# A four-network graph kernel on one core: boundary sums written by a plain scatter, basis matrices loaded and split beside it, node weights loaded inside the main block

## The chip, the cores and the metric

The kernel runs on one core of a Trainium2 chip. The metric is the device time of one execution in microseconds. A profile of one execution is read beside three timed runs.

## The reference

Four graph networks are applied one after the other to x (18,870 nodes of 256 floats), each on the layer-normalised and rectified x, and each result is added to x. There are 9,435 edges.

```python
# net 0, four layers          h = layer_norm(x) @ conv_w[i];  agg = segment_sum(h[src] * w, dst);  x = x + relu(agg + conv_b[i])
#        then                 x @ post_w + post_b
# net 1                       msg = w * (x @ W_eff.T)[src], small messages set to zero;  out = segment_sum(msg, dst) + b
# net 2, two layers (_rgcn_layer)
hsrc, coef = h[src], comp[etypes]                  # basis: 10 matrices of 256 x 256
for b in range(10):
    msg = msg + coef[:, b:b + 1] * (hsrc @ basis[b])
agg = segment_sum(msg * enorm, dst);  h = relu(agg + bias + h @ loop_w)
# then h + h_init, layer norm with ln_g and ln_b
# net 3                       relu(x[src] + x[dst] + edge_attr), summed by src and by dst; two matmuls with batch norm
```

## The kernel before, in words

Everything is float32. Nodes lie in 148 tiles of 128 rows, edges, sorted by destination, in 74 chunks of 128 (`NC`). Loops over nodes take four tiles a step (37 steps), loops over edges two chunks a step (37 steps).

The program is a row of stages. Each is an `nc.Block()`, in which every engine runs its own list of instructions and waits by semaphores; at the end of a block all engines meet at a barrier, and then `Mem.zero` clears the semaphores of the stage. Nothing of a later block is started before the barrier of the earlier one. So the work between two main loops lies open in the time, whatever it is. The stages around the change are `l0_layers` (net 0's layers), `nodes_l0` (its last matmul over all nodes), `l1_weights`, `l1_edges` with `sum_edges` (net 1), `l2_edges` for layer 1 and layer 2 (net 2's edges), `nodes_l2` (net 2's nodes), `l3_edges` and `nodes_l3` (net 3).

An edge stage sums the messages of each destination within a chunk by a matmul with a 0/1 matrix (`C.same_d`), and writes the rows of a chunk to a table in HBM. A destination whose edges lie across a chunk's end has only part of its sum there. `carry_over` mends this after the loop, in a block of its own: SP reads the last row of each chunk (`tail`, 74 rows of 1 KB, L690), VectorE takes the bias off (L697), TensorE brings each to the chunk in which the sum goes on (L704), VectorE copies the result (`more`, L699), and GpSimd scatters it into the table by an indirect DMA that adds to what lies there (L709). GpSimd waits for its landing, and the block ends. `carry_over` is called five times: after net 1, after both relational layers, and twice in net 3 (`l3c`, `l3sc`).

`load_all` (L716) is a block too: SP issues loads and waits for all. It stands before `nodes_l0` (biases of three layers, then `W` and `b` of the stage), between them a block in which VectorE makes index tables `map3` and `fix3`; in each `l2_edges` it loads the ten basis matrices, 128 partitions of 20 rows of 1 KB in two halves (`raw`), and before `nodes_l2` two weights and two rows. After the load in `l2_edges` another block, `split_in_two` (L1033), makes of every matrix two float32r parts on VectorE: `high`, a rounded copy (L1040), and `low`, the rest (L1042), so that three matmuls give a product of full precision.

In `l2_edges` the order in each step is written out by `run_steps` and `walk` with lags: GpSimd gathers rows of `node_sums` (L1514), joins them to the resident `XS`, fetches `comp`; TensorE turns and multiplies (L1581, 60 matmuls of 512 columns a step); VectorE weighs the products into `M` (L1679). GpSimd's ring of gathered rows is two steps deep in layer 1 and four in layer 2. `nodes_l2` starts with eight gathers of 3 KB rows on GpSimd and a join (L1775).

## Time and profile before

| | |
|---|---|
| three timed runs, median | 4695.76 us (4693.11 to 4702.72) |
| the profiled execution | 4687.59 us |
| its span, first to last instruction | 4686.1 us |
| mean granted TensorE clock | 0.858 |
| busy PE / VectorE / ScalarE / GpSimd | 77% / 60% / 36% / 43% |
| DMA, mean | 115 GB/s |

No engine is busy through the whole span, since each stage has its own limit. The shares above do not tell what a stretch between two loops costs; for this a timeline of the stretch is read, in which each row has the time at which the engine had been idle in brackets, with what ended it.

### The profile page before, as it was taken

What the parts mean: (1) busy time and instruction counts of PE and PEld (TensorE: products, weight loads), DVE (VectorE), ACT (ScalarE), POOL (GpSimd) and SP (SyncE); (2) the same over time, 40 slices, a digit from 0 to 9 for tenths busy, and PEclk for the clock granted to TensorE, in tenths of its full rate; (3) what the DMA queues carried; (4) which work ended last, traced back from release to release, by engine and by line L of the source; (5) the groups of instructions that cost most, each with busy time, mean ns of one, the idle gap of its engine ahead of it and who ended that gap; (6) DMA issues with size and microseconds to landing.
All of it is one profiled execution on the core that took longest, in us unless ns stands there. A gap on an engine that the chain in (4) does not pass through costs nothing. (4 is left out here: it accounts for less than half of the span.)

```text
span 4686.1 us, 64167 instructions
## 1 busy us (share of the span) xinstructions
PE 3598.1 (77%) x17336; PEld 2831.8 (60%) x17336; DVE 2788.7 (60%) x7595; ACT 1681.1 (36%) x3980; POOL 2001.1 (43%) x1837
## 2 busy tenths in 40 slices
PE   2565898878878399999599995999322537699985
PEld 1454566647766288888488884777211335578874
DVE  5446776657766377676466664888444435545553
ACT  0232643337768222221011112555343023345553
POOL 0562465547755255553233325776476634400000
PEclk5896999987779799999799997999655777899995
DMA  7103454446642322221111115665354756600019
GB/s 292 64 4 57 125 146 129 127 131 176 186 124 90 107 61 69 65 66 51 58 37 37 36 29 190 225 225 184 117 168 153 249 144 186 177 0 0 0 45 286
DMA packets 425784, 541.07 MB, mean 115 GB/s; under 512 B 72747, under 2 KB 367606, under 8 KB 425468
## 3 DMA queue, kind: packets, MB, share of 16 engines
q1 hardware_dynamic: 346077, 323.32, 21.4%
q0 software_dynamic: 79520, 215.56, 17.0%
q8 instruction: 80, 1.31, 0.1%
q14 instruction: 107, 0.88, 0.1%
HBM read 322.97 MB, written 215.73 MB: 115 GB/s over the span
## 5 line engine op out<-in xcount | busy, mean ns | idle before, releaser
L1679 DVE SCALAR_TENSOR_TENSOR l2e_M<-psum,coef,l2e_M 128x256 f32<-128x256 f32 x1332 | 581.1, 479 | 283.5 <-PE psum L1581 257.5
L1581 PE MATMUL psum<-l2e_Bhigh,l2e_gThigh 128*128 128x512 f32 x1480 | 581.0, 393 | 10.1 <-DVE l2e_M L1679 10.1
L1581 PE MATMUL psum<-l2e_Blow,l2e_gThigh 128*128 128x512 f32 x1480 | 577.7, 390 | 0.0
L1581 PE MATMUL psum<-l2e_Bhigh,l2e_gTlow 128*128 128x512 f32 x1480 | 577.1, 390 | 0.0
L1613 ACT ACTIVATE l2e_gThigh<-psum 128x512 fp32r<-128x512 f32 x74 | 44.2, 598 | 897.8 <-PE psum L1557 897.8
L1542 POOL TENSOR_TENSOR l2e_Mlow<-l2e_M,l2e_Mhigh 128x512 fp32r<-128x512 f32 x74 | 95.5, 1290 | 629.0 <-ACT l2e_Mhigh L1630 629.0
L1005 PE MATMUL psum<-l_W,l_aggT 128*128 128x256 f32 x1184 | 325.7, 398 | 0.0
L1581 PEld LDWEIGHTS psum<-l2e_Bhigh,l2e_gThigh 128*128 128x128 f32 x1480 | 278.8, 188 | 68.5 <-DVE l2e_M L1679 12.6
L1581 PEld LDWEIGHTS psum<-l2e_Bhigh,l2e_gTlow 128*128 128x128 f32 x1480 | 278.4, 188 | 58.5
L1581 PEld LDWEIGHTS psum<-l2e_Blow,l2e_gThigh 128*128 128x128 f32 x1480 | 278.6, 188 | 55.5
L872 POOL DMA_INDIRECT l_G<-sums,sorted_rec x222 | 239.8, 1080 | 142.7 <-PE psum L992 94.5
L2158 PE MATMUL psum<-ne_H 128*128 128x257 f32 x592 | 180.9, 472 | 132.1 <-DVE ne_H L2141 131.4
L1964 PE MATMUL psum<-l_M,l_seg 128*128 128x256 f32 x148 | 76.3, 672 | 231.5 <-ACT l_seg L1952 231.5
L2158 PEld LDWEIGHTS psum<-ne_H 128*128 128x128 f32 x592 | 139.2, 241 | 168.2 <-DVE ne_H L2141 100.2
L1005 PEld LDWEIGHTS psum<-l_W,l_aggT 128*128 128x128 f32 x1184 | 205.0, 193 | 34.7 <-issue 0.7
L449 DVE BATCH_NORM_STATS2 l_n_st<-l_G 128x6 f32<-128x256 f32 x370 | 135.6, 417 | 151.5 <-DMA l_G<-x,sorted_rec 138.3
L1068 POOL DMA_INDIRECT ne_Gd<-sums,slot_of x148 | 139.9, 946 | 189.5 <-DVE ne_H L2141 133.7
L1090 PE MATMUL psum<-na_W,na_yT 128*128 128x256 f32 x592 | 184.2, 479 | 38.4 <-ACT na_yT L1191 38.4
L1964 PEld LDWEIGHTS psum<-l_M,l_seg 128*128 128x128 f32 x148 | 43.4, 324 | 264.1 <-ACT l_seg L1952 153.0
L1090 PEld LDWEIGHTS psum<-na_W,na_yT 128*128 128x128 f32 x592 | 142.9, 248 | 67.6 <-ACT na_yT L1191 28.3
L1901 POOL DMA_INDIRECT l_G<-x,sorted_rec x148 | 148.4, 1003 | 80.7 <-issue 44.8
L1514 POOL DMA_INDIRECT l2e_G<-node_sums,map x148 | 140.8, 951 | 94.3 <-POOLq L1036 55.3
(440 smaller groups left out, 9289.4 us busy)
## 6 DMA issues: line engine op xcount, KB each, us to landing
sums<-R SPq DMA_DIRECT2D x148, 256.0 KB
node_sums<-zero SPq DMA_DIRECT2D x1, 18944.0 KB
dense_sums<-zero SPq DMA_DIRECT2D x1, 18944.0 KB
na_X<-in_x SPq DMA_DIRECT2D x37, 512.0 KB, 4.9
x<-na_X SPq DMA_DIRECT2D x37, 512.0 KB, 3.6
node_sums<-l2e_res SPq DMA_DIRECT2D x74, 256.0 KB, 2.2
nd_X<-x SPq DMA_DIRECT2D x37, 512.0 KB, 3.4
x<-nd_X SPq DMA_DIRECT2D x37, 512.0 KB, 3.3
```

What stands on the lines that cost most here:

```text
L449: nc.vector.bn_stats(self.st[:, par, k, :], tile[:, k, :]).then_inc(self.sampled, 1)
L872: nc.gpsimd.indirect_dma_start(out=G[:, g % 4, j, :], out_offset=None, in_=tables[i - 1] if i else A["x"], in_offset=bass.IndirectOffsetOn ...
L1005: nc.tensor.matmul(out, aggT[:, g % 2, 2 * j + h, :], W[:, i % 2, h, :], start=h == 0, stop=False)
L1068: nc.gpsimd.indirect_dma_start(out=G[:, r, j, :], out_offset=None, in_=table, in_offset=bass.IndirectOffsetOnAxis(ap=slot_of[:, s * KT + j ...
L1090: ins = nc.tensor.matmul(C.bank[banks + k // 2][:, (k % 2) * D:(k % 2 + 1) * D], xT[:, h, k * P:(k + 1) * P], W[:, h, :], start=h == 0, st ...
L1514: nc.gpsimd.indirect_dma_start(out=G[:, par, j, :], out_offset=None, in_=flat, in_offset=bass.IndirectOffsetOnAxis(ap=C.map3[layer - 1][:, ...
L1542: nc.gpsimd.tensor_tensor(Mp[1][:, par, :, :], M[:, par, :, :], Mp[0][:, par, :, :], ALU.subtract).then_inc(mlow, 1)
L1581: ins = nc.tensor.matmul(C.bank[1 + (i + 2 * par) % 4][:, :], gT[x][:, par, 2 * j + h, :], B[y][:, h, 2 * p:2 * p + 2, :].rearrange("p b d ...
L1679: ins = nc.vector.scalar_tensor_tensor(out=out, in0=bank, scalar=c, in1=out, op0=ALU.mult, op1=ALU.add)
L1901: nc.gpsimd.indirect_dma_start(out=G[:, r, f * KC + j, :], out_offset=None, in_=x3, in_offset=edge_index(C, s * KC + j, field)).then_inc(g ...
L1964: ins = nc.tensor.matmul(C.bank[par][:, j * D:(j + 1) * D], seg[:, par, j, :], M[:, r, j, :], start=True, stop=True)
L2158: nc.tensor.matmul(C.bank[h][:, 0:D + 1], H[:, r, k, h * P:(h + 1) * P], H[:, r, k, :], start=first(s, 1) and k == 0, stop=last_step(s, n) ...
```

## The change

In `carry_over` the first row of each chunk (`head`) is read too, by a second DMA. VectorE adds it to the brought sum as it takes that from PSUM, and the scatter writes whole rows without adding. The function takes two further things. `split` is a list of (whole, high, low): ScalarE makes each `high` as its rows have landed (`raw`), VectorE makes each `low` after its own two steps. `late` is called on SP behind the three small DMAs.

`load_all` and `split_in_two` are gone from `l2_edges`. One half of the basis matrices has a tile of its own (`raw[0]`), which lives through nets 1 and 2. Its rows for layer 1 are issued by SP at the start of `l1_edges` (`early`), with the 256 KB of `l2_lw1`; its rows for layer 2 at the start of `l2_edges` of layer 1. The other half is issued in `carry_over` by `late`, each time. `high` and `low` are held in one pair of tiles for both layers.

`nodes_l0` and `nodes_l2` issue their weights in their own block, ahead of the first rows of x, and the engines that use them wait for them. The three biases are loaded in `nodes_l0`; the index tables are made at the end of VectorE's list in `l0_layers`.

```diff
-def carry_over(nc, C, tag, k, table, bias, flat=None, fix=None):
+def carry_over(nc, C, tag, k, table, bias, flat=None, fix=None, split=(), raw=(), late=None):
...
+        ends = table[0:EP, :].rearrange("(c p) d -> p c d", p=P)
...
-                sp.dma_start(tail[0:NC, :], table[0:EP, :].rearrange("(c p) d -> p c d", p=P)[P - 1]).then_inc(read, 16)
+                sp.dma_start(tail[0:NC, :], ends[P - 1]).then_inc(read, 16)
+                sp.dma_start(head[0:NC, :], ends[0]).then_inc(read, 16)
                 sp.dma_start(table[ZROW:ZROW + 1, :], bias[0:1, :]).then_inc(zero, 16)
+                if late:
+                    late(sp)
                 sp.wait_ge(zero, 16)
 
             @block.vector
             def _(dve):
-                dve.wait_ge(read, 16)
+                dve.wait_ge(read, 32)
                 nc.vector.tensor_tensor(tail[0:NC, :], tail[0:NC, :], bias[0:NC, :], ALU.subtract).then_inc(plain, 1)
                 dve.wait_ge(summed, 1)
-                nc.vector.tensor_copy(more[0:NC, :], C.bank[0][0:NC, 0:D]).then_inc(copied, 1)
+                nc.vector.tensor_tensor(more[0:NC, :], C.bank[0][0:NC, 0:D], head[0:NC, :], ALU.add).then_inc(copied, 1)
+                for i, (whole, high, low) in enumerate(split):
+                    dve.wait_ge(rounded, i + 1)
+                    nc.vector.tensor_tensor(low, whole, high, ALU.subtract).then_inc(cut, 1)
+
+            @block.scalar
+            def _(act):
+                for (whole, high, low), here in zip(split, raw):
+                    act.wait_ge(*here)
+                    nc.scalar.activation(high, whole, ACT.Copy).then_inc(rounded, 1)
...
-                                             in_=more[0:NC, :], in_offset=None, compute_op=ALU.add).then_inc(added, 16)
-                pool.wait_ge(added, 16)
+                                             in_=more[0:NC, :], in_offset=None).then_inc(put, 16)
+                pool.wait_ge(put, 16)
...
-def nodes_l0(nc, C, A, total, x1):
+def nodes_l0(nc, C, A, total, x1, biases):
...
-        load_all(nc, C, "na", [(W[:, :, :], A["l0_pw"].rearrange("(h p) d -> p h d", p=P)), (b[:, :], A["l0_pb"].broadcast_to([P, D]))])
...
+                sp.dma_start(W[:, :, :], A["l0_pw"].rearrange("(h p) d -> p h d", p=P)).then_inc(ready, 16)
+                sp.dma_start(b[:, :], A["l0_pb"].broadcast_to([P, D])).then_inc(ready, 16)
+                for j, name in enumerate(("l1_b", "l2_bias1", "l2_bias2")):
+                    sp.dma_start(biases[:, j, :], A[name].broadcast_to([P, D])).then_inc(later, 16)
                 run_steps(sp, n, [(0, load), (4, lambda s, r: keep_x.put(sp, s, r, summed, x1, X1[:, r % 2, :, :]))], 4)
...
         with nc.Block() as block:                       # l1_edges
+            @block.sync
+            def _(sp):
+                early(sp)
...
-        with ExitStack() as load:                       # l2_edges
-            raw = Mem(nc, load).sb(f"{tag}_raw", [P, 2, NB, D])
-            rawL = Mem(nc, load).sb(f"{tag}_rawL", [P, 2, D])
-            load_all(nc, C, tag, [(raw[:, h, :, :], A[f"l2_basis{layer}"][:, h * P:(h + 1) * P, :].rearrange("b p d -> p b d")) for h in range(2)] +
-                     ([(rawL[:, :, :], A["l2_lw1"].rearrange("(h p) d -> p h d", p=P))] if head else []))
-            split_in_two(nc, Mem(nc, load), f"{tag}_B", [(raw[:, h, :, :], B[0][:, h, :, :], B[1][:, h, :, :]) for h in range(2)] +
...
             @block.sync
             def _(sp):
+                if early:
+                    early(sp)
...
-        load_all(nc, C, "nd", [(W1[:, :, :], A["l2_lw1"].rearrange("(h p) d -> p h d", p=P)),
...
+                for tile, name in ((W1, "l2_lw1"), (W2, "l2_lw2")):
+                    sp.dma_start(tile[:, :, :], A[name].rearrange("(h p) d -> p h d", p=P)).then_inc(ready, 16)
+                for tile, name in ((g, "l2_g"), (b, "l2_b")):
+                    sp.dma_start(tile[:, :], A[name].broadcast_to([P, D])).then_inc(ready, 16)
...
+            def basis_rows(sp, layer, h):
+                sp.dma_start(raw[h][:, :, :], A[f"l2_basis{layer}"][:, h * P:(h + 1) * P, :].rearrange("b p d -> p b d")).then_inc(raw_in[h], 16)
+
+            def first_rows(sp):
+                sp.dma_start(rawL[:, :, :], A["l2_lw1"].rearrange("(h p) d -> p h d", p=P)).then_inc(rawL_in, 16)
+                basis_rows(sp, 1, 0)
...
+            def carry_and_split(tag, layer, loop):
+                with ExitStack() as half:
+                    raw[1:] = [Mem(nc, half).sb(f"l2_raw1_{layer}", [P, 10, D])]
+                    carry_over(nc, C, tag, 0, sums[:, layer - 1, :], biases[:, layer - 1, :], flat, C.fix3[layer - 1],
+                               loop + [(raw[h][:, :, :], B[0][:, h, :, :], B[1][:, h, :, :]) for h in range(2)],
+                               [(rawL_in, 16)][:len(loop)] + [(raw_in[h], 16 * layer) for h in range(2)], lambda sp: basis_rows(sp, layer, 1))
+            carry_and_split("l1", 1, [(rawL[:, :, :], L[0][:, :, :], L[1][:, :, :])])
+            l2_edges(nc, C, A, 1, XS, sums, biases[:, 1, :], B, L, attr_d, lambda sp: basis_rows(sp, 2, 0))
+            carry_and_split("l2c1", 2, [])
+            l2_edges(nc, C, A, 2, XS, sums, biases[:, 2, :], B, None)
+        carry_over(nc, C, "l2c2", 0, sums[:, 2, :], biases[:, 2, :], flat, C.fix3[2])
```

SP's list between `l0_layers` and the first rows of x in `nodes_l0`, before (a branch marks the end or the start of a block, the row `ISA` clears semaphores):

```order
L723 DMA layer_bias<-in_l_b 128x256
L723 DMA layer_bias<-in_l_bias 128x256 x2
L719 UNCONDITIONAL_BRANCH
L118 ISA
L720 UNCONDITIONAL_BRANCH
L723 DMA na_W<-in_l_pw 128x2x256
L723 DMA na_b<-in_l_pb 128x256
L719 UNCONDITIONAL_BRANCH
L118 ISA
L1117 UNCONDITIONAL_BRANCH
L1122 DMA na_X<-in_x 128x4x256 x5
```

and now:

```order
L118 ISA x2
L1141 UNCONDITIONAL_BRANCH
L1147 DMA na_W<-in_l_pw 128x2x256
L1148 DMA na_b<-in_l_pb 128x256
L1150 DMA layer_bias<-in_l_b 128x256
L1150 DMA layer_bias<-in_l_bias 128x256 x2
L1146 DMA na_X<-in_x 128x4x256 x5
```

The five small loads stand in front of the first `na_X`, with no block's end between them.

VectorE's list after the last evacuation of net 1 (`l1s_res`), before; `l_tail` and `l_more` are the tiles of `carry_over`, `l2e_raw` the basis matrices, `l2e_rawL` the 256 KB of `l2_lw1`:

```order
L697 TENSOR_TENSOR l_tail<-l_tail,layer_bias 74x256
L699 COPY l_more<-psum 74x256
L687 UNCONDITIONAL_BRANCH
L1037 UNCONDITIONAL_BRANCH
L1040 CAST l2e_Bhigh<-l2e_raw 128x2560
L1042 TENSOR_TENSOR l2e_Blow<-l2e_raw,l2e_Bhigh 128x2560
L1040 CAST l2e_Bhigh<-l2e_raw 128x2560
L1042 TENSOR_TENSOR l2e_Blow<-l2e_raw,l2e_Bhigh 128x2560
L1040 CAST l2e_Lhigh<-l2e_rawL 128x512
L1042 TENSOR_TENSOR l2e_Llow<-l2e_rawL,l2e_Lhigh 128x512
L1036 UNCONDITIONAL_BRANCH
L1636 UNCONDITIONAL_BRANCH
```

and now, in one block, without the three roundings, which ScalarE does:

```order
L702 TENSOR_TENSOR l_tail<-l_tail,layer_bias 74x256
L704 TENSOR_TENSOR l_more<-psum,l_head 74x256
L707 TENSOR_TENSOR l_Llow<-l_rawL,l_Lhigh 128x512
L707 TENSOR_TENSOR l_Blow<-l_raw,l_Bhigh 128x2560
L707 TENSOR_TENSOR l_Blow<-l_raw_1,l_Bhigh 128x2560
L689 UNCONDITIONAL_BRANCH
L1667 UNCONDITIONAL_BRANCH
L449 BN_STATS l2e_n_st<-XS 128x6 x2
```

SP's list at the same place, before:

```order
L690 DMA l_tail<-node_sums 74x256
L691 DMA node_sums<-layer_bias 1x256
L687 UNCONDITIONAL_BRANCH
L118 ISA x3
L720 UNCONDITIONAL_BRANCH
L723 DMA l2e_raw<-in_l_basis 128x10x256 x2
L723 DMA l2e_rawL<-in_l_lw 128x2x256
```

and now, to the first stores of the relational layer:

```order
L692 DMA l_tail<-node_sums 74x256
L693 DMA l_head<-node_sums 74x256
L694 DMA node_sums<-layer_bias 1x256
L2483 DMA l_raw_1<-in_l_basis 128x10x256
L689 UNCONDITIONAL_BRANCH
L118 ISA
L1725 UNCONDITIONAL_BRANCH
L2483 DMA l_raw<-in_l_basis 128x10x256
L1736 DMA attr_d<-attr_rows 128x2x256
L1732 DMA node_sums<-l2e_res 128x2x256
```

`l_raw_1` is the half that `late` issues, and the `l_raw` behind it the half for layer 2. The half for layer 1 has moved up to the start of `l1_edges`.

## Rows read from the trace of the kernel before

**Rows 1.** Windows: us; busy PE, PEld, DVE, ACT, POOL; clock, DMA share, GB/s.

```profile
1583.26:1606.39 23.13, 0.00 (x0) 0.00 (x0) 9.58 (x6) 0.00 (x0) 0.00 (x0) 0.50 0.39 126
...
2271.00:2827.00 556.00, 541.71 (x2516) 452.36 (x2516) 366.52 (x814) 58.16 (x148) 166.41 (x148) 0.98 0.12 35
```

**Rows 2.** Timeline, `l0_layers` to `nodes_l0`: start, duration, operation [idle before, releaser].

```profile
1020.69 1.38 POOL L878 DMA_INDIRECT sums<-l_fix,fix_row  x1 [19.81 <-DVE l_fix L943]
1032.00 0.36 SPq L723 DMA_DIRECT2D layer_bias<-in_l_b  x1
...
1038.70 0.38 SPq L723 DMA_DIRECT2D na_W<-in_l_pw  x1
...
1042.61 13.18 SPq L1122 DMA_DIRECT2D na_X<-in_x  x5
1043.23 0.97 POOL L1068 DMA_INDIRECT na_G<-sums,slot_of  x1 [21.16 <-POOLq L719]
...
1046.85 1.41 DVE L449 BATCH_NORM_STATS2 na_n_st<-na_X 128x6 f32<-128x256 f32 x4 [8.41 <-DMA na_X<-in_x]
...
1054.02 2.47 DVE L1150 TENSOR_TENSOR na_Y<-na_Y,na_G 128x1024 f32<-128x1024 f32 x1 [1.91 <-DMA na_G<-sums,slot_of]
1055.55 1.77 POOL L1068 DMA_INDIRECT na_G<-sums,slot_of  x1 [0.16 <-issue]
```

**Rows 3.** Timeline, end of layer 1 to the first relational layer.

```profile
1569.58 0.28 SPq L690 DMA_DIRECT2D l_tail<-node_sums  x1
...
1572.99 0.42 DVE L697 TENSOR_TENSOR l_tail<-l_tail,layer_bias 74x256 f32<-74x256 f32 x1 [6.36 <-DMA l_tail<-node_sums]
...
1575.36 2.33 POOL L709 DMA_INDIRECT node_sums<-l_more,fix  x1 [87.90 <-DVEq L687]
1584.05 1.17 SPq L723 DMA_DIRECT2D l2e_raw<-in_l_basis  x2
...
1597.27 2.83 DVE L1042 TENSOR_TENSOR l2e_Blow<-l2e_raw,l2e_Bhigh 128x2560 fp32r<-128x2560 f32 x1
...
1604.73 0.69 DVE L1042 TENSOR_TENSOR l2e_Llow<-l2e_rawL,l2e_Lhigh 128x512 fp32r<-128x512 f32 x1
1606.39 0.99 POOL L1514 DMA_INDIRECT l2e_G<-node_sums,map  x1 [28.70 <-POOLq L1036]
```

**Rows 4.** Timeline, between the two relational layers.

```profile
2251.53 1.10 SPq L723 DMA_DIRECT2D l2e_raw<-in_l_basis  x2
...
2271.35 1.00 POOL L1514 DMA_INDIRECT l2e_G<-node_sums,map  x1 [26.59 <-POOLq L1036]
```

**Rows 5.** Timeline, second relational layer to `nodes_l2`.

```profile
2844.34 0.92 SPq L723 DMA_DIRECT2D nd_W<-in_l_lw  x2
...
2849.71 0.93 SPq L1751 DMA_DIRECT2D nd_X<-x  x2
2850.35 0.98 POOL L1766 DMA_INDIRECT nd_G<-node_sums,slot_of  x1 [12.48 <-POOLq L719]
...
2860.64 2.33 POOL L1775 TENSOR_TENSOR nd_X<-nd_X,nd_G 128x1024 f32<-128x1024 f32 x1 [0.50 <-DMA nd_G<-node_sums,slot_of]
```

**Rows 6.** DMA view: queue, count, KB each, median us to landing.

```profile
Wt<-in_l_wt SPq DMA_DIRECT2D x1, 256.0 KB, 2.7
...
sums<-l_fix,fix_row POOLq DMA_INDIRECT x4, 4.6
...
node_sums<-l_more,fix POOLq DMA_INDIRECT x1, 7.9
```

**Rows 7.** Tile view of `l2e_raw`, last line: four loads of 1,280 KB.

```profile
DMA to landing us min/median/max: 6.1/7.9/9.7
```

**Rows 8.** Timeline, one ACT copy of 128x1024.

```profile
1058.55 1.02 ACT L1191 ACTIVATE na_yT<-psum 128x1024 f32<-128x1024 f32 x1 [4.34 <-PE psum L1082]
```

**Rows 9.** Timeline, the same PE matmul early and later in the second relational layer.

```profile
2283.76 0.63 PE L1581 MATMUL psum<-l2e_Blow,l2e_gThigh 128*128 128x512 f32 x1
...
2290.16 0.39 PE L1581 MATMUL psum<-l2e_Blow,l2e_gThigh 128*128 128x512 f32 x1
```

More of the change, by code:

```diff
@@ L1267, in _, with l1_edges @@
                     nc.tensor.matmul(C.bank[0][:, 0:1], C.ones[:, :], cs[:, h:h + 1], start=h == 0, stop=h == 1).then_inc(t, 1)
-def l1_edges(nc, C, A, x1, XS, sums, bias, Wt):
+def l1_edges(nc, C, A, x1, XS, sums, bias, Wt, early):
     n = EDGE_STEPS
@@ L1454, in _, with l2_edges @@
                 all_landed(sp, stored, n)
-def l2_edges(nc, C, A, layer, XS, sums, bias, attr_d=None):
+def l2_edges(nc, C, A, layer, XS, sums, bias, B, L, attr_d=None, early=None):
     n = EDGE_STEPS
```

77 lines of the change are left out of this document (41 added, 36 removed).

## The prediction, as it was put on record

> **What bounds the kernel now.** I read the windows by stage first, to see that the main loops are busy: the second relational layer keeps TensorE at work for 541.7 of 556 us at a granted clock of 0.98, while the 23.1 us between its predecessor's block of loads and first gather hold nothing but six VectorE instructions (9.6 us) and no TensorE at all [rows 1]. The change touches no instruction inside a main loop. So the question is only how long the seams between the loops are, and what of them stays. For this I read the timelines of the seams, and in each the time of SP's first load, of the last landing, and of GpSimd's first gather in the next loop, since that gather starts the next chain. The reader is to see in them that each seam is a plain sum: nothing else runs beside it [rows 2 to 5]. Then the DMA view, for how long a scatter with and without adding takes to land [rows 6], and the tile view of the basis rows [rows 7].
>
> All times here are of the profiled execution, 4687.6 us. The median of the timed runs is 4695.8, 8.2 us more. I make the sum against the first and put the saving on the second, since the changed kernel will be timed the same way.
>
> **The carry block alone** (five times). The scatter-add takes 7.9 us from issue to landing; the plain scatter of the same 74 rows at the end of each layer of net 0 takes 4.6 [rows 6]. That is 3.3 less. Against it stands the `head` read. VectorE starts 3.41 us after the issue of `tail`, alone in the queue [rows 3]. The second read is issued 0.3 us later, which is the least that it costs; at most it costs as much again as the moving of the first. I take the 256 KB load, 2.7 us to landing [rows 6], as a transfer that is mostly fixed cost: tail's 74 KB then have at most some 1.5 us of moving in them. I take 0.7 between 0.3 and 1.5, nearer to the low end, as both are small. The addition from PSUM stands where the copy stood, at the same size; zero. Net gain 2.6 for each carry block with nothing beside it (three: after the second relational layer, `l3c`, `l3sc`).
>
> The tail read is slow for its size. By the Trainium skill (DMA: Bandwidth & Descriptors, "Why a DMA increments its semaphore by 16 and not by 1") a transfer goes over the largest number of engines up to 16 that divides its outer dimension, two for 74 rows, and the lowest-numbered ones; head would queue behind tail on the same two. The trace's 3.41 us against 2.7 for a load three times as large leans that way. By the rule head costs the upper bound, 1.5, and the five blocks together 4 us more than I count.
>
> **Net 1 to the first relational layer.** Before: first basis load issued 1584.05, first gather 1606.39, so 22.3 us of load, split and block ends [rows 3]. Now both halves are split inside the carry block. What ends last there? ScalarE copies 1,024 columns in 1.02 us [rows 8], so 2,560 in at most 2.6. The half that `late` issues goes out about 1 us behind `tail`, near 1570.6, and lands 6.1 us later (the shortest of the four [rows 7], the one with nothing ahead) at 1576.7; its `high` is there at 1579.3. VectorE ends `more` at 1575.75 (0.7 later than before), then 0.69 + 2.83 with small gaps to 1579.35, and the last subtraction to 1582.2 [rows 3]. The scatter is triggered at 1576.1, while VectorE is in a subtraction with both inputs in SBUF. In `nodes_l0` such an overlap held GpSimd: an indirect DMA begun at 1055.55 under VectorE's addition of 1054.02 to 1056.49 took 1.77 us, where the others take 0.97 [rows 2]. I let the scatter wait for the end of the first long subtraction, 3.3 us, and get in while VectorE changes over to the next. Then it lands at 1579.35 + 4.6 = 1583.95, later than the split's end, and it ends the block. The gather follows 1.0 us behind (as 1605.42 to 1606.39 now), at 1585.0. Saved: 1606.4 - 1585.0 = 21.4. Bounds: the scatter not held at all, the split ends it at 1582.2, saved 23.2; the scatter held behind all three subtractions, saved 18.6.
>
> By the Trainium skill (SBUF — State Buffer, "Who interferes with whom") a VectorE instruction with two SBUF inputs blocks a GpSimd instruction that reads SBUF, while the same section infers that descriptor generation, which needs the write side, is not held by it. By the first half the sum is as here; by the second it is 1.8 us better here and 1.9 at the next seam. The trace's 1.77 us speaks for the first.
>
> **Between the relational layers.** 2251.53 to 2271.35 is 19.8 us [rows 4]. Plus 3.3 for the scatter, minus 0.7 for head, minus 2.5 for being held (one long subtraction, already begun), minus 0.2 because GpSimd's first instruction comes that much behind SP's: 19.7. Bounds 16.5 and 21.6, as above.
>
> **The early half.** It is issued at the start of `l1_edges` (with 256 KB more) and of the first relational loop, beside the first gathers. Those of net 1 are waited for, but its loop has GpSimd four steps ahead and catches up; I count 0.5 lost, between 0 and 2.5. In the relational loop nothing is ahead: GpSimd's ring is two steps and the first join waits for the first two gathers. 1,280 KB take 6.1 us alone [rows 7], 256 KB, as much as the first pair of gathers, 2.7 [rows 6]. If the gathers' packets wait for the load they land up to 3.4 late, if they take turns about 1. I take 2.0, between 0 and 5.
>
> **`l0_layers` to `nodes_l0`.** From the first bias load at 1032.00 to the first x rows at 1042.61 there are 10.6 us, two load blocks and the block of index tables [rows 2]. The tables now stand in VectorE's list behind the last `l_fix`, beside the scatter of 1020.69 with its 4.6 us; their 1 us is hidden. If that cover were gone it would cost that 1 us. The five small loads stay ahead of x and their issue takes 2.1 us. Another 1.0 goes for their 0.77 MB, which delay the rows: two loads of 1.28 MB land at 6.1 and 9.7 us, so 1.28 MB take 3.6 us and 0.77 MB 2.2, mostly while they are still being issued. Saved 7.4; bounds 5 (this stage starts against the DMA engines: VectorE waits for the sums until 1054.02, 11 us after the first gather) and 10.6. The gap before, from the landing at 1025.3 to 1032.0, I leave as it is.
>
> **Into `nodes_l2`.** From the first weight load at 2844.34 to the first x rows at 2849.71 there are 5.4 us [rows 5], which go. GpSimd's first join at 2860.64 had waited only 0.5 us for its rows: eight gathers set it, and they move forward with the block. 0.77 MB now run beside them; up to 3 us lost, I take 1.5. VectorE's and TensorE's waits for the weights end long before, as their first work comes 12 us in. With the carry block: 2.6 + 5.4 - 1.5 = 6.5; bounds 4 and 8.5.
>
> **Sum.** 7.4 - 0.5 + 21.4 - 2.0 + 19.7 + 6.5 + 2 x 2.6 = 57.7 us. 4687.6 - 57.7 = 4629.9 for a profiled execution, 4695.8 - 57.7 = 4638 for the median. The bounds of all terms together give 40 to 70 less; they will not all fall on one side, and 48 to 67 is the forecast's own range.
>
> **Rivals.**
> - *The gathers start earlier but the loops do not.* If the starts of `nodes_l0` and `nodes_l2` wait for the DMA engines, and the first relational loop too, the terms 7.4, 5.4 and 2.0 come to about 3, 1 and -5, so 46 us saved, 4650. For it: VectorE's 1.91 us wait for gathered rows [rows 2]. Against: the join that waited 0.5 us [rows 5].
> - *The split becomes the bound of the carry blocks.* VectorE holds GpSimd through all its subtractions, or the late half lands at 9.7 us instead of 6.1. Then 18.6 and 16.5 instead of 21.4 and 19.7, and with head at 1.5 another 4 us: saved 47.7, 4648.
> - *The plain scatter is no cheaper* in these places, so the change does not do what it says there: the 4.6 us may belong to a table that no one reads meanwhile. Then 3.3 go from five blocks, 16.5 us: saved 41, 4655.
> - *Better than forecast:* no hold, loads that take turns, head at 0.3: 1.8 + 1.9 + 2 + 1 + 2 = 8.7 more, 4629.
> - *Slower than before.* One mechanism can eat 58 us: TensorE's granted clock in the relational loops. The same matmul takes 0.63 us at the lower level (clock 0.5, 1.2 GHz, after a seam without TensorE work) and 0.39 at the upper [rows 9]. 37 steps x 60 x 2 layers, 4,440 of these matmuls, stand in the two loops; 240 more of them at the lower level, 5%, cost 58 us and the change is even. The clock is low after idle seams, and these become shorter, so the row speaks against it; at 10% it would be 4695.8 - 57.7 + 107 = 4745.
>
> **How the numbers follow.** Forecast (48 to 67 us saved) 0.60; starts that do not pass on 0.13; split as bound 0.08; scatter no cheaper 0.05; better 0.10; slower 0.03; no change for a reason that I do not see 0.01. What a measurement can tell from no change is 0.2%, 9.4 us. All but the last two cases lie beyond it: faster 0.96, same 0.01, slower 0.03. The range goes from the better case, with the timed runs' own 5 us of spread, to the first three rivals: 4620 to 4656.
>
> **What would show each step.** The five scatters: landing 4.6 us, not 7.9, but with a longer GpSimd row in the two blocks that split. VectorE's first step in the carry blocks 3.4 to 5 us after the issue of `tail`. Between the carry block's last landing and the next gather 1 us. First gather of the relational layers 21 and 20 us nearer to `l_tail`'s issue than the 36.8 us of net 1 [rows 3]. The first x rows of `nodes_l0` 2.2 us behind the first small load, and its first sums-addition 7 us nearer. The main loops as long as before, within 1 us each; if one of them is longer or its clock lower, the forecast is wrong by that, whatever the seams do.

## The result, and the profile after

Timed on one chip, the changed kernel takes 4650.8 us (median of 4 runs, 4646.7 to 4653.7) and the kernel before 4694.4. The ratio is 0.9904, with a 95% interval of 0.9887 to 0.9921: faster by 44 us, between 37 and 53. A second series in the experiments gave 0.9902 (0.9887 to 0.9918). The forecast was 4638 us, 58 us less; the value lies in the range of 4620 to 4656, and the gain is three quarters of what was forecast. It is below the 48 to 67 us of the forecast's own case; the range holds it only since it takes in the three rivals below.

The profiled executions have spans of 4686.1 and 4645.1 us, 41.0 less. The seams of the kernel before, in [rows 2 to 5], can be followed one by one in the kernel after. These are rows of its timeline; the columns are those of [rows 2].

`l0_layers` to `nodes_l0`, after:

```profile
1032.13 0.39 SPq L1147 DMA_DIRECT2D na_W<-in_l_pw  x1
...
1032.64 0.98 POOL L1092 DMA_INDIRECT na_G<-sums,slot_of  x1 [10.45 <-POOLq L872]
...
1033.54 0.97 SPq L1150 DMA_DIRECT2D layer_bias<-in_l_bias  x2
...
1045.60 1.41 DVE L449 BATCH_NORM_STATS2 na_n_st<-na_X 128x6 f32<-128x256 f32 x4 [13.24 <-DMA na_X<-in_x]
...
1052.34 1.41 DVE L449 BATCH_NORM_STATS2 na_n_st<-na_X 128x6 f32<-128x256 f32 x4 [4.18 <-DMA na_X<-in_x]
...
1054.82 1.23 DVE L1183 TENSOR_TENSOR na_Y<-na_Y,na_G 128x1024 f32<-128x1024 f32 x1
```

The block starts 10.5 us sooner than the first x load of before (1042.61 in [rows 2]), but the first x rows are used only 1.25 us sooner and the first sum comes 0.8 later. Both waits are for `na_X`: x stands behind five small loads.

How much of the start is kept is less sure. The executions below whose `nodes_l0` is that of the changed kernel, this one among them, are nine. In all of them the first statistics come 12.6 to 13.6 us after the block's first load and the first sum 22.0 to 23.0, but from that load to `tail` of net 1 they take 530.0 to 534.8 us (534.61 here). The kernel before, of which there is one trace, took 537.6 from its first bias load. So the saving up to `tail` lies between 2.8 and 7.5 us by the execution, and this one is near the least.

Net 1 to the first relational layer, after:

```profile
1566.74 0.28 SPq L692 DMA_DIRECT2D l_tail<-node_sums  x1
1567.08 0.32 SPq L693 DMA_DIRECT2D l_head<-node_sums  x1
...
1572.94 0.42 DVE L702 TENSOR_TENSOR l_tail<-l_tail,layer_bias 74x256 f32<-74x256 f32 x1 [9.00 <-DMA l_head<-node_sums]
...
1575.32 4.27 POOL L723 DMA_INDIRECT node_sums<-l_more,fix  x1 [89.76 <-DVE l_more L704]
1575.53 2.81 DVE L707 TENSOR_TENSOR l_Blow<-l_raw,l_Bhigh 128x2560 fp32r<-128x2560 f32 x1
1576.43 2.34 ACT L713 ACTIVATE l_Bhigh<-l_raw 128x2560 fp32r<-128x2560 f32 x1 [7.01 <-DMA l_raw<-in_l_basis]
1578.80 2.83 DVE L707 TENSOR_TENSOR l_Blow<-l_raw,l_Bhigh 128x2560 fp32r<-128x2560 f32 x1 [0.46 <-ACT l_Bhigh L713]
1584.42 0.98 POOL L1545 DMA_INDIRECT l2e_G<-node_sums,map  x1 [4.83 <-POOLq L689]
1590.82 1.26 POOL L1568 TENSOR_TENSOR XS<-XS,l2e_G 128x512 f32<-128x512 f32 x1 [1.66 <-DMA l2e_G<-node_sums,map]
```

From the issue of `tail` to the first gather it is 17.68 us in place of 36.81 [rows 3]. VectorE starts 6.20 us after `tail` where it was 3.41, and the row names `l_head` as what it waited for. The scatter's row is 4.27 us long. The first join comes 6.40 us after the gather. Before it was 4.78, from the gather at 1606.39 [rows 3] to this row of the kernel before:

```profile
1611.17 1.27 POOL L1537 TENSOR_TENSOR XS<-XS,l2e_G 128x512 f32<-128x512 f32 x1
```

Into `nodes_l2`, and then the carry block `l3c`, after:

```profile
2790.10 0.28 SPq L692 DMA_DIRECT2D l2c_tail<-node_sums  x1
...
2804.15 0.99 POOL L1802 DMA_INDIRECT nd_G<-node_sums,slot_of  x1 [5.02 <-POOLq L689]
...
2818.28 2.33 POOL L1811 TENSOR_TENSOR nd_X<-nd_X,nd_G 128x1024 f32<-128x1024 f32 x1 [4.38 <-DMA nd_X<-x]
...
3582.32 0.28 SPq L692 DMA_DIRECT2D l3c_tail<-sums  x1
3582.66 0.32 SPq L693 DMA_DIRECT2D l3c_head<-sums  x1
...
3587.56 0.42 DVE L702 TENSOR_TENSOR l3c_tail<-l3c_tail,layer_bias 74x256 f32<-74x256 f32 x1 [10.22 <-DMA l3c_head<-sums]
...
3589.93 1.35 POOL L723 DMA_INDIRECT sums<-l3c_more,fix_row  x1 [12.48 <-DVEq L689]
3596.01 1.92 SPq L2052 DMA_DIRECT2D l3s_M<-by_src  x4
```

The gather of `nodes_l2` starts 46.2 us sooner than in [rows 5], the join only 42.4. The join now waits 4.38 us, for x rows. The same block `l3c` in the kernel before:

```profile
3624.82 0.28 SPq L690 DMA_DIRECT2D l3c_tail<-sums  x1
...
3628.43 0.42 DVE L697 TENSOR_TENSOR l3c_tail<-l3c_tail,layer_bias 74x256 f32<-74x256 f32 x1 [8.95 <-DMA l3c_tail<-sums]
...
3630.80 2.33 POOL L709 DMA_INDIRECT sums<-l3c_more,fix_row  x1 [11.17 <-DVEq L687]
...
3639.72 0.41 SPq L2010 DMA_DIRECT2D l3s_M<-by_src  x1
```

Nothing but the carry block lies between `tail` and the next load here: 14.90 us before, 13.69 after. The scatter's part got 2.8 us shorter (from its issue to the next load 8.92 and 6.08), and VectorE's start 1.6 us later (3.61 and 5.24 after `tail`).

Seam by seam, each as the difference of two distances in the traces:

| place, from / to | before | after | saved | forecast |
|---|---|---|---|---|
| start of the trace to `tail` of net 1 (`nodes_l0` and the early half beside it) | 1569.58 | 1566.74 | 2.8 | 6.9 |
| `tail` to first gather, first relational layer | 36.81 | 17.68 | 19.1 | 21.4 |
| that gather to the next `tail` (early half beside it) | 630.22 | 631.32 | -1.1 | -2.0 |
| `tail` to first gather, second relational layer | 34.74 | 16.96 | 17.8 | 19.7 |
| that gather to the next `tail` | 558.41 | 557.40 | 1.0 | 0 |
| `tail` to first join of `nodes_l2` | 30.88 | 28.18 | 2.7 | 6.5 |
| that join to `tail` of `l3c` | 764.18 | 764.04 | 0.1 | 0 |
| block `l3c` | 14.90 | 13.69 | 1.2 | 2.6 |
| `l3s`, to the next `tail` | 115.92 | 117.18 | -1.3 | 0 |
| block `l3sc` | 14.44 | 13.11 | 1.3 | 2.6 |
| from there to the end | 916.0 | 918.8 | -2.8 | 0 |
| sum | | | 41.0 | 57.7 |

The last loops hold the same work in both, and a second profile of the changed kernel put 912.2 in the last line; so 3 us either way are what two executions differ by, and more in `nodes_l0`, as said. The windows of the second relational layer's loop say that the granted clock did not move; in the first it is 0.98 in both kernels, too. Columns as in [rows 1]; the kernel before first, then after:

```profile
2271.35:2829.76 558.41, 541.71 (x2516) 452.36 (x2516) 366.52 (x814) 58.16 (x148) 166.41 (x148) 0.98 0.12 35
```

```profile
2232.70:2790.10 557.40, 540.57 (x2516) 451.88 (x2516) 366.32 (x814) 58.21 (x148) 166.64 (x148) 0.98 0.12 35
```

Leaving out what the loops differ by, the seams saved 44 us of 57.7. What is missing is, in this pair of traces, in three kinds of places: `nodes_l0` (4.1), the five reads of `head` (6.9 together, by VectorE's starts against the 0.7 each of the forecast) and the start of `nodes_l2` (2.3). With another execution the 4.1 could be nothing; the late start of `nodes_l0` is in all of them. What makes each late was then tried.

### The profile page after: what moved, and what is told of

It reads as the page before. It is cut to its first block and busy times, and to the rows that moved or that the text cites. A ratio compares the mean times of both kernels' runs of the same rounds, so it can differ in the third digit from the quotient of the medians.

```text
span 4645.1 us, 64076 instructions
## 1 busy us (share of the span) xinstructions
PE 3600.5 (78%) x17336; PEld 2834.2 (61%) x17336; DVE 2777.5 (60%) x7590; ACT 1691.4 (36%) x3985; POOL 1999.2 (43%) x1837
## 5 line engine op out<-in xcount | busy, mean ns | idle before, releaser
L1612 PE MATMUL psum<-l_Bhigh,l2e_gThigh 128*128 128x512 f32 x1480 | 581.0, 393 | 9.0 <-DVE l2e_M L1710 9.0
L1612 PE MATMUL psum<-l_Blow,l2e_gThigh 128*128 128x512 f32 x1480 | 577.2, 390 | 0.0
L1612 PE MATMUL psum<-l_Bhigh,l2e_gTlow 128*128 128x512 f32 x1480 | 576.7, 390 | 0.0
L1612 PEld LDWEIGHTS psum<-l_Bhigh,l2e_gThigh 128*128 128x128 f32 x1480 | 278.7, 188 | 67.1 <-DVE l2e_M L1710 11.5
L1612 PEld LDWEIGHTS psum<-l_Bhigh,l2e_gTlow 128*128 128x128 f32 x1480 | 278.3, 188 | 58.5
L1612 PEld LDWEIGHTS psum<-l_Blow,l2e_gThigh 128*128 128x128 f32 x1480 | 278.6, 188 | 55.2
L1016 PE MATMUL psum<-l_seg,l_G 128*128 128x128 f32 x888 | 134.1, 296 | 46.7 <-ACT l_seg L983 46.7
```

What stands on the lines that cost most here:

```text
L1016: ins = nc.tensor.matmul(C.bank[g % 2][:, q * P:(q + 1) * P], x, seg[:, g % 2, j, :], start=True, stop=True)
L1612: ins = nc.tensor.matmul(C.bank[1 + (i + 2 * par) % 4][:, :], gT[x][:, par, 2 * j + h, :], B[y][:, h, 2 * p:2 * p + 2, :].rearrange("p b d ...
```

## The experiments

The edits are to the changed kernel, unless said. "Ratio" is against the kernel before, with its 95% interval. Most effects are of 1 to 10 us in 4650, so the verdict of an experiment is read from its trace, which is of one execution. Distances within a seam repeat within some 0.7 us where the code is the same, whole loops differ by 3 us and more.

### Why the read of `head` costs 2 us and not 0.7

**Another queue for `head`.**

```diff
-                sp.dma_start(head[0:NC, :], ends[0]).then_inc(read, 16)
...
             def _(act):
+                act.dma_start(head[0:NC, :], ends[0]).then_inc(read, 16)
```

> The changed kernel, with one edit in the five carry blocks: `head` is read through ScalarE's DMA queue, `tail` still through SyncE's. In the changed kernel VectorE starts 5.2 us after the issue of `tail` where no big load stands behind (`l3c`, `l3sc`) and 6.2 and 5.9 where one does; before it was 3.4. Theory 1 (both reads of 74 rows are served by the same two DMA engines, one after the other): the queue doesn't matter, VectorE still starts 5.0 to 5.3 us after `tail` in `l3c` and `l3sc`, and near 6 in the two others. Theory 2 (a second transfer in one queue costs some 1.9 us of its own, whatever it moves): with a queue for each, 3.4 to 3.8 us in `l3c` and `l3sc`, so 1.5 us less in each of the five blocks, some 8 us in all.

Ratio 0.989 (0.987 to 0.991). In `l3c`:

```profile
3581.42 0.28 SPq L692 DMA_DIRECT2D l3c_tail<-sums  x1
3581.43 0.26 ACTq L710 DMA_DIRECT2D l3c_head<-sums  x1
...
3586.90 0.42 DVE L701 TENSOR_TENSOR l3c_tail<-l3c_tail,layer_bias 74x256 f32<-74x256 f32 x1 [10.61 <-DMA l3c_head<-sums]
```

Issued at the same instant from two queues, the two reads are both there 5.48 us later, no sooner than from one queue (5.24). `l3sc` gave 5.22. So the queue is not the cause, and theory 2 falls.

**64 and 10 rows.**

```diff
-                sp.dma_start(tail[0:NC, :], ends[P - 1]).then_inc(read, 16)
-                sp.dma_start(head[0:NC, :], ends[0]).then_inc(read, 16)
+                for part in (slice(0, 64), slice(64, NC)):
+                    sp.dma_start(tail[part, :], ends[P - 1][part]).then_inc(read, 16)
+                for part in (slice(0, 64), slice(64, NC)):
+                    sp.dma_start(head[part, :], ends[0][part]).then_inc(read, 16)
...
-                dve.wait_ge(read, 32)
+                dve.wait_ge(read, 64)
```

> The changed kernel, with one edit in the five carry blocks: `tail` and `head` are each read as 64 rows and then 10 rows, four transfers on SyncE's queue in place of two. Theory 1 (a read of 74 rows is served by two DMA engines only, and that is what makes it slow): 64 and 10 rows are spread over many, each lands some 2.2 us after its issue, the last is issued 1.1 us after the first, so VectorE starts 3.3 to 3.8 us after the first issue in `l3c` and `l3sc` (5.2 now), and at most 4.5 in the two blocks with the big load behind (6.2 and 5.9 now). Theory 2 (each transfer in the queue costs some 1.9 us of its own): 3.4 + 3 x 1.9 = 9 us in all five.

Ratio 0.9872 (0.9852 to 0.9892). In `l3c`, and at the end of net 1:

```profile
3577.53 1.08 SPq L693 DMA_DIRECT2D l3c_tail<-sums  x2
3578.66 1.03 SPq L695 DMA_DIRECT2D l3c_head<-sums  x2
3580.95 0.42 DVE L704 TENSOR_TENSOR l3c_tail<-l3c_tail,layer_bias 74x256 f32<-74x256 f32 x1 [8.41 <-DMA l3c_head<-sums]
...
1562.81 1.13 SPq L693 DMA_DIRECT2D l_tail<-node_sums  x2
...
1566.20 0.42 DVE L704 TENSOR_TENSOR l_tail<-l_tail,layer_bias 74x256 f32<-74x256 f32 x1 [6.20 <-DMA l_head<-node_sums]
```

Four transfers with the same bytes are there 3.39 to 3.55 us after the first issue in all five blocks (3.42 and 3.39 here), where two took 5.2 to 6.2, and one alone 3.4. Twice as many transfers in the queue, and sooner. That is as theory 1 has it, and 5 us from theory 2. The Trainium skill (DMA: Bandwidth & Descriptors, "Why a DMA increments its semaphore by 16 and not by 1") has the rule: the outer dimension of 74 rows allows two engines, 64 rows sixteen. No row here shows which engine moved what; the times fit the rule.

There was one more effect, unforeseen: the late half of the basis rows, behind them in the queue, was used 8.6 us after its issue in the changed kernel (1567.80 to 1576.43) and is used after 6.0 here (1565.35 to 1571.34). The narrow reads delay what comes behind them, too. With `tail` alone ahead, as in "adding put back" below, it is 6.8 and 6.9 us in the two places. Part of the 2.6 us is only the later issue, 2.5 us after `tail` in place of 1.1: counted from `tail`, the half is used after 8.5 us in place of 9.7.

### Whether the subtraction holds the scatter

**Subtractions ahead of the carry.**

```diff
+                def lows(some):
+                    for i in some:
+                        whole, high, low = split[i]
+                        dve.wait_ge(rounded, i + 1)
+                        nc.vector.tensor_tensor(low, whole, high, ALU.subtract).then_inc(cut, 1)
+                lows(range(len(split) - 1))
                 dve.wait_ge(read, 32)
                 nc.vector.tensor_tensor(tail[0:NC, :], tail[0:NC, :], bias[0:NC, :], ALU.subtract).then_inc(plain, 1)
...
-                for i, (whole, high, low) in enumerate(split):
-                    dve.wait_ge(rounded, i + 1)
-                    nc.vector.tensor_tensor(low, whole, high, ALU.subtract).then_inc(cut, 1)
+                lows(range(max(len(split) - 1, 0), len(split)))
```

> The changed kernel, with one edit in the two carry blocks that split: VectorE does every subtraction but the last ahead of the carry (it sits idle there until 1572.94, and the `high` of the first half is ready at 1569.4), so no subtraction runs when the scatter is triggered. Theory 1 (the subtraction, with both inputs in SBUF, holds GpSimd's scatter): the scatter's row goes from 4.27 and 3.68 us to the 1.37 of the third block, it lands 4.6 us after its issue in place of 7.9, and the block then ends with the last subtraction at about 1581.6: first gather of the first relational layer 16.0 us after the issue of `tail` (17.7 now), of the second 15.7 (17.0 now). 3 us in all. Rival (the row is long because the 1.28 MB load is moving then): row stays at 3.5 to 4.3, gathers where they are, within 0.3.

Ratio 0.989 (0.9873 to 0.9906).

```profile
1567.47 2.82 DVE L705 TENSOR_TENSOR l_Blow<-l_raw,l_Bhigh 128x2560 fp32r<-128x2560 f32 x1 [1.53 <-ACT l_Bhigh L717]
...
1573.20 1.37 POOL L727 DMA_INDIRECT node_sums<-l_more,fix  x1 [89.67 <-DVE l_more L710]
1574.34 2.34 ACT L717 ACTIVATE l_Bhigh<-l_raw 128x2560 fp32r<-128x2560 f32 x1 [6.90 <-DMA l_raw<-in_l_basis]
1576.70 2.83 DVE L705 TENSOR_TENSOR l_Blow<-l_raw,l_Bhigh 128x2560 fp32r<-128x2560 f32 x1 [3.81 <-ACT l_Bhigh L717]
1580.48 0.98 POOL L1549 DMA_INDIRECT l2e_G<-node_sums,map  x1 [5.91 <-POOLq L689]
```

The row is 1.37 us, the scatter lands 4.9 us after its issue, and the last subtraction ends the block: gathers at 15.72 and 15.89 us after `tail`, as theory 1 had it. The load of 1.28 MB is still moving at 1573.20, so it is not what made the row long. ScalarE's copies are not either: in the repaired carry block below one of them starts with the scatter, and the row keeps its length.

```profile
1570.96 1.27 ACT L719 ACTIVATE l_Bhigh<-l_raw 128x1280 fp32r<-128x1280 f32 x1 [4.03 <-DMA l_raw<-in_l_basis]
1570.98 1.37 POOL L729 DMA_INDIRECT node_sums<-l_more,fix  x1 [88.39 <-DVE l_more L712]
```

In the changed kernel the row ends 1.25 us after the end of the long subtraction (1578.34 to 1579.59), in the next seam 1.26 us. That is near a row's usual length, as if it had begun when VectorE let go.

**Adding put back.** The carry blocks as before the change (adding scatter, no `head`), everything else as changed.

> The changed kernel with the carry blocks' scatter turned back: it adds into the table again, `head` is not read, `more` is copied from PSUM; splits and early loads stay as in the changed kernel. This measures the first part of the change by itself. Theory 1 (adding costs 3.2 us more at the DMA, the read of `head` 1.9): the three blocks without a split are 1.2 to 1.3 us longer (14.9 and 14.4 from `tail` to the next load after `l3c` and `l3sc`); in the two that split the trigger comes 2.7 us sooner and is held by the subtractions all the same, gather at 16.5 to 17.5 us after `tail` (17.7 and 17.0 now), so there the plain scatter brings under 1 us. In all 3 to 5 us slower than the changed kernel, which the time can hardly show. Rival (the plain scatter brings what the 7.9 and 4.6 us say, 3.3 in each block): 20 us or more to the next gather in the two, and 17 after `l3c`.

4648.6 us beside 4642.9 for the changed kernel on the same chip; ratio 0.9912 (0.9893 to 0.993).

```profile
1572.86 5.23 POOL L722 DMA_INDIRECT node_sums<-l_more,fix  x1 [87.59 <-DVE l_more L703]
...
1584.93 0.99 POOL L1544 DMA_INDIRECT l2e_G<-node_sums,map  x1 [6.84 <-POOLq L689]
```

Blocks `l3c` and `l3sc` take 15.07 and 14.30 us, and the gathers come 18.39 and 18.04 after `tail`. Against the changed kernel's profile of the same series (17.24 and 16.68) the plain scatter, with the read of `head` that it needs, brings 1.2 and 1.4 us there, and 1.5, 1.3 and 1.1 in the blocks without a split. So it brings 6.4 us in the five (5.6 by the medians, less than these can tell), and the rival with 3.3 in each is out. This also says where the gain comes from: of the 44 us some 6 are the scatter's, and the rest is that the loads and splits no longer stand by themselves. The expectation of 16.5 to 17.5 was 0.9 and 0.5 too low for the two gathers: the adding scatter's row is longer when it is held too, 5.23 us, and it lands 10.8 us after its issue. VectorE starts 3.94 and 3.96 us after `tail` here, where the kernel before had 3.41 and 3.44, so the late load costs it 0.5 by itself.

### What makes `nodes_l0` and `nodes_l2` late

**X rows ahead of the small loads,** in both stages:

```diff
                     sp.dma_start(X[:, r, :, :], rows(A["x"], s, KT)).then_inc(xread[r], 16)
-                sp.dma_start(W[:, :, :], A["l0_pw"].rearrange("(h p) d -> p h d", p=P)).then_inc(ready, 16)
-                sp.dma_start(b[:, :], A["l0_pb"].broadcast_to([P, D])).then_inc(ready, 16)
...
+                    if isinstance(s, int) and s == 1:
+                        sp.dma_start(W[:, :, :], A["l0_pw"].rearrange("(h p) d -> p h d", p=P)).then_inc(ready, 16)
+                        sp.dma_start(b[:, :], A["l0_pb"].broadcast_to([P, D])).then_inc(ready, 16)
+                    if isinstance(s, int) and s == 3:
+                        for j, name in enumerate(("l1_b", "l2_bias1", "l2_bias2")):
...
```

> The changed kernel, with one edit in `nodes_l0` and one in `nodes_l2`: the first two loads of x rows are issued ahead of the weights and biases (which follow them; the three layer biases behind the fourth x load). In the changed kernel VectorE's first statistics in `nodes_l0` start 13 us after the block's first instruction, because x is fifth or later in the queue, and the first join of `nodes_l2` waits 4.4 us for x. Theory 1 (the small loads in front take these microseconds): first statistics 4 to 5 us after the block's start, the whole stage ends 5 to 8 us earlier; in `nodes_l2` the join waits for the gathers as before the change and comes 10.3 to 11.5 us after the first gather (14.1 now), 3 us earlier. 8 to 11 us in all. Rival (the gathers and loads together fill the DMA engines at the start, whatever the order): statistics come early, but the first sum of `nodes_l0` and the first join stay where they are, and the whole gains under 3 us.

Ratio 0.9868 (0.9852 to 0.9885), 4639.0 us.

```profile
1035.43 0.94 SPq L1146 DMA_DIRECT2D na_X<-in_x  x2
...
1039.69 1.40 DVE L449 BATCH_NORM_STATS2 na_n_st<-na_X 128x6 f32<-128x256 f32 x4 [4.02 <-DMA na_X<-in_x]
...
1048.11 1.23 DVE L1185 TENSOR_TENSOR na_Y<-na_Y,na_G 128x1024 f32<-128x1024 f32 x1 [3.16 <-DMA na_G<-sums,slot_of]
```

First statistics 4.3 us after the block's first load, first sum 12.7 us after it (22.7 in the changed kernel), and the sum waits for gathered rows, as before the change. From the first load to `tail` of net 1 it is 520.9 us, against 534.6. (This execution reached the block 3.3 us later; the distances leave that out.) The kernel with all repairs, with the same order, has 4.3 and 12.5 us at the start and 525.1 to `tail`. So `nodes_l0` is theory 1: the order in the queue sets the start. To the end it brings between 5 and 14 us (520.9 and 525.1 against 530.0 to 534.8); the forecast of 5 to 8 cannot be told from more. In `nodes_l2` it was half wrong: the join came 12.5 us after the gather, not 10.3 to 11.5, and waited for the gathers. From there to `tail` of `l3c` it took 768.8 us, against 763.2 to 766.5 with the stage unedited, so nothing of it was left at the end.

**Only the layer biases later.**

> The changed kernel with one edit in `nodes_l0`: only the three layer biases (0.38 MB, each one row of 1 KB read 128 times) move behind the fourth x load; weights and their bias (0.38 MB) stay ahead of x. First statistics come 13.5 us after the block's first instruction in the changed kernel, 4.3 with x first. Theory 1 (the three bias loads are slow ones, 5.4 to 7.8 us each, and hold what stands behind them): 5.5 to 7.5 us. Theory 2 (each load ahead costs by its bytes): the half of them gone brings half, 8.5 to 9.5 us. Theory 3 (the first gathers of sums, running beside x, are what makes it late): 11 us or more.

Ratio 0.9887 (0.9868 to 0.9905). First load 1035.16, first statistics 1043.51: 8.35 us, just below the 8.5 of theory 2: of the 9.2 us that x first brings here, the biases alone bring 5.1. The first sum comes 15.4 us after the first load, 7.3 of the 10.0 that x first brings. To `tail` it is 523.9 us, between the two executions with x first, so the shares at the end cannot be told apart. Theory 3 is out. In the changed kernel these loads of 128 KB land after 5.4 and 7.8 us, longer than 256 KB of weights with 2.9. From the DMA view after (columns as in [rows 6]):

```profile
na_W<-in_l_pw SPq DMA_DIRECT2D x1, 256.0 KB, 2.9
layer_bias<-in_l_bias SPq DMA_DIRECT2D x2, 128.0 KB, 7.8
```

In the kernel before, with nothing else beside them, the two took 4.0. Their form alone is not what makes them slow: `na_b`, of the same size and form and second in the queue, lands after 3.1 us in the changed kernel. What does, the gathers beside them or the loads ahead of them, was not tried apart.

**Weights of `nodes_l2` after the first join.**

```diff
...
                     if s >= 2:
                         sp.wait_ge(joined, s - 1)
+                    if s == 2:
+                        for tile, name in ((W1, "l2_lw1"), (W2, "l2_lw2")):
+                            sp.dma_start(tile[:, :, :], A[name].rearrange("(h p) d -> p h d", p=P)).then_inc(ready, 16)
+                        for tile, name in ((g, "l2_g"), (b, "l2_b")):
+                            sp.dma_start(tile[:, :], A[name].broadcast_to([P, D])).then_inc(ready, 16)
                     sp.dma_start(X1[:, s % 2, :, :], rows(x1, s, KT)).then_inc(xread[s % 2], 16)
...
```

> The changed kernel, with one edit in `nodes_l2`: the four loads of weights and norm constants (0.77 MB) are issued after the first join, so neither the first x rows nor the first gathers run beside them; each engine waits for them where it first needs them. With x ahead of them but still beside the gathers, the first join came 12.5 us after the first gather (14.1 in the changed kernel, 10.3 before). Theory 1 (the 0.77 MB take the gathers' bandwidth): 10.2 to 10.8 us. Rival (the gathers are slower because the block starts right behind the scatter, or because of x rows): 12 us or more.

Ratio 0.9894 (0.9874 to 0.9913).

```profile
2803.59 0.99 POOL L1802 DMA_INDIRECT nd_G<-node_sums,slot_of  x1 [5.03 <-POOLq L689]
...
2813.34 2.35 POOL L1811 TENSOR_TENSOR nd_X<-nd_X,nd_G 128x1024 f32<-128x1024 f32 x1
```

9.75 us, less than forecast and with no wait: eight gathers of 1.25 us set it. The 0.77 MB had cost 4.4 against the trace shown above, 3.0 to 5.0 against all with the stage unedited (12.7 to 14.7 from gather to join). From the gather to `tail` of `l3c` it is 772.7 us here and 776.0 in the kernel with all repairs, against 775.9 to 781.2 unedited (778.2 in the trace above). So some of it is kept to the end of the stage; how much, the loop's own spread hides.

### The early half

```diff
                 if early:
+                    sp.wait_ge(evac, 1)
                     early(sp)
```

> The changed kernel, with one edit: SyncE issues the early half of the second layer's basis rows in the first relational loop only after the first step's sums are evacuated (about 70 us in), not at the loop's start. Theory 1 (the 1.28 MB beside the first gathers makes them late): the first join comes 4.8 us after the first gather, as before the change (6.4 now), and the loop is 1.0 to 1.6 us shorter, from the first gather to the next `tail` 630.2 as before against 631.3 now. Rival (the late first join has another cause, such as the scatter just landed or the four gathers alone): join stays at 6.0 to 6.4.

Ratio 0.9898 (0.9878 to 0.9918).

```profile
1585.56 0.98 POOL L1545 DMA_INDIRECT l2e_G<-node_sums,map  x1 [4.81 <-POOLq L689]
...
1590.31 1.27 POOL L1568 TENSOR_TENSOR XS<-XS,l2e_G 128x512 f32<-128x512 f32 x1
```

4.75 us from gather to join, as before (4.78). The whole loop came out at 630.5 us. That is as expected, but a second profile of the changed kernel had 633.8 for it, so only the 1.6 us at the start are shown, not what is left of them at its end. The kernel with all repairs has 4.77 from gather to join.

### The repairs together

**The carry blocks:** reads of 64 and 10 rows, halves of the basis rows in two pieces, and all subtractions but the last two ahead of the carry.

> The changed kernel, with three edits in the carry blocks: `tail` and `head` read as 64 and 10 rows; the halves of the basis rows split in two pieces each, the late half also loaded in two; and all subtractions but the last two ahead of the carry. From the issue of `tail` to the next gather it is 17.7 and 17.0 us in the changed kernel, 14.9 and 14.8 with the reads alone, 15.7 and 15.9 with the subtractions alone. If what each showed holds together: VectorE starts the carry at 4.4 us (the last early subtraction ends there), the scatter is triggered at 6.8 and lands 4.6 us later at 11.4, the late pieces are split by 11.0, the gather comes at 12.5 us; between 12.2 and 13.2 in both places. So 5.2 and 4.5 us less than now there, and 1.9 in each of the three other carry blocks: 15 us in all. Rival (the four reads and the pieces cost what they bring, by their number of transfers and instructions): the gather at 14.5 us or later.

Ratio 0.987 (0.9853 to 0.9886), 4627.3 us, with 4689.0 for the kernel before on that chip. Gathers at 13.04 and 12.65 us after `tail`, inside the 12.2 to 13.2 that was expected, and scatter rows of 1.37 and 1.38. The five seams are 14.2 us shorter together, where 15 was expected; the rival with 14.5 or later is out.

**The changed kernel again, and all repairs.**

> The changed kernel itself, unedited, for more rounds beside the combined version on one chip. Expected: 0.990 of the time before, 44 us less, within 0.987 to 0.992; no theory differs here.

> The changed kernel with all repairs: the repaired carry blocks (14 us less by their seams: 4.6, 4.3, 1.9, 1.4 and 1.9), the x rows of `nodes_l0` ahead of its small loads (10 to 13 us by the trace with that edit: 520.9 us from the block's start to `tail`, 534.6 in the changed kernel), weights of `nodes_l2` after the first join (4.4 us), the early half of the second basis after the first step (1 us). If the seams are a plain sum, 29 to 32 us less than the changed kernel: 0.984 of the time before, some 4620 us. Rival (the gain of one place is given back in the next loop, as part of the change's own gain seemed to be): under 20 us less.

Changed kernel: 4642.9 us, ratio 0.9902 (0.9887 to 0.9918). All repairs: 4613.4 us (4611.5 to 4618.7), ratio 0.9839 (0.9826 to 0.9853). The two intervals are apart; 29.5 us lie between the medians, in the 29 to 32 of the sum, and the nearest two runs are 23.6 apart, so the rival with under 20 is out. Of the sum, the 10 to 13 for the x rows is no firm number, as said; so the agreement within 3 us is in part luck, and a few us given back in the loops would not show. The seam at the end of net 1 in the last kernel:

```profile
1558.01 1.13 SPq L693 DMA_DIRECT2D l_tail<-node_sums  x2
...
1562.46 0.41 DVE L710 TENSOR_TENSOR l_tail<-l_tail,layer_bias 74x256 f32<-74x256 f32 x1
...
1564.83 1.37 POOL L729 DMA_INDIRECT node_sums<-l_more,fix  x1 [88.40 <-DVE l_more L712]
...
1571.06 0.98 POOL L1553 DMA_INDIRECT l2e_G<-node_sums,map  x1 [4.86 <-POOLq L689]
```

13.05 us where the kernel before had 36.81.

## Why the prediction was right or wrong

The direction, and that the gain is a sum over the seams with the loops as they were, came out. The sum was 14 us too high by the timed runs, and the 44 us lie below the 48 at which the forecast's own case ended. By its steps:

- **Scatter, 3.3 us in each carry block.** Between its issue and the next load 2.8 us less in `l3c`; the landings there went from 8.1 to 5.2 us, in `l3sc` from 7.5 to 4.5. The mechanism holds, a little smaller; the rival that it is no cheaper in these places is out.
- **`head`, 0.7 us.** Wrong, and the largest miss. Measured by VectorE's start 1.6 us in `l3c` and `l3sc`, 1.9 into `nodes_l2`, and 2.5 to 2.8 with the late load behind (0.5 of it the load's own): 10.4 us in five blocks instead of 3.5. The prediction had the rule on two engines before it and chose a value near the low end "as both are small". Small is not what counts there: one read of 74 KB already took longer than a load of 256 KB, 3.4 us against 2.7, and a second one waits for the first. Even the upper bound of 1.5, worked out from the 256 KB load, was too low: that load has 128 rows, and four reads with the same bytes, of 64 and 10 rows, were there in 3.4 us.
- **The hold, 3.3 and 2.5 us.** Right, and of the two readings that the prediction weighed the first, that a VectorE instruction with two SBUF inputs holds the scatter: the rows were 2.9 and 2.3 us longer than the free 1.37. The block end at 14.4 us after `tail` was forecast, the gather came at 17.7 instead of 15.4, and 2.1 of these 2.3 are `head`.
- **The late half at 6.1 us after its issue.** Wrong, 8.6 and 8.3, since the load counted as the one with nothing ahead stands behind two narrow reads (6.8 behind one, 6.0 behind the split ones); it cost nothing there, since the scatter ended the block. It decides as soon as the scatter is free, as with the subtractions first.
- **`l0_layers` to `nodes_l0`, 7.4 us.** Its reasoning was wrong at the start of the stage: the first sum was to come 7 us nearer and came no nearer (22.7 us after the first load, 22.0 before). Up to `tail` 2.8 us were saved in this execution, below its own bound of 5, and up to 7.5 in others, so the size at the end is not settled. (Its own terms, 10.6 less 2.1 less 1.0, give 7.5.) The step priced the small loads by their bytes (0.77 MB at the rate between two large loads: 1.0 us of delay). The first statistics came 11.1 us after x was issued, where 4.2 were needed before. The rows of [rows 2] had no second place with loads ahead of x, and so it should have kept a bound near zero. And the step looked at the first sum's wait for gathered rows only, while VectorE has the second step's statistics ahead of that sum.
- **The early half, 0.5 and 2.0 us.** Right: nothing to be seen in net 1's loop (187.4 us from the load of `Wt` to `tail` in both kernels), and 1.6 us in the relational one.
- **Into `nodes_l2`, 6.5 us.** Mis-sized: 2.7. The contention was 3.8 (2.4 to 4.4 over the executions) and not 1.5, `head` 1.9 and not 0.7, and the rest of the block went as forecast.
- **TensorE's clock.** No change in the loops (0.98 before and after), so the slower case had nothing in it.

The rival that came nearest is "the starts do not pass on" with 46 us. Its sizes fit the starts of `nodes_l0` and `nodes_l2`, and are wrong for the relational loop (5 us, measured 1.1 to 1.6). In `nodes_l0` its reason, the DMA engines, is wrong too: the order in the queue was it. It has nothing for `head`, which took 6.9; so that its 46 are near the 44 is luck.

## What to carry to other kernels

Two narrow transfers (74 rows here) are not free beside each other: split them into a part with 64 rows and a rest before pricing or hiding them. When loads move from a block of their own into the block that uses other data, put them behind the first tile of that data, or behind the first step. Before a few microseconds in a loop are believed, compare executions of the same code: `nodes_l0` alone differed by 4.8. And where work is put beside a GpSimd scatter or gather, order VectorE so that no long subtraction or addition on two SBUF inputs runs when the trigger comes.

## What the runs showed that was not expected

- A read of 74 rows of 1 KB takes 3.4 us to where VectorE uses it, two of them 5.2 to 5.5 from one queue or from two; cut into 64 and 10, all four are there in 3.4 us. The 1.28 MB load queued behind takes 8.6 us with two narrow reads ahead, 6.8 with one, and 6.0 with the split ones (issued 1.5 us later then).
- Three bias loads of 128 KB (one row of 1 KB read 128 times) put off the first sum of the stage that they stood ahead of by 7.3 us. In a block of their own, in the kernel before, they land after 3.5 to 4.1 us, in the changed kernel after 5.4 to 8.9.
- A held scatter pays the hold in full and nothing more: plain 1.37 us and 4.9 to landing free, 4.27 and 7.9 held; adding 2.33 and 7.9 free, 5.23 and 10.8 held.
